# Eight cores, one transformer layer: contiguous token runs of four lengths in place of equal interleaved shares

**Profile.** How to read it: one execution, slowest core, us unless ns; L and a number is a source line. 1 busy time by engine, 2 the same in 40 slices (tenths; PEclk the granted TensorE clock), 3 DMA queues, 4 the chain that set the end, 5 groups by cost and what they waited for, 6 DMA issues and landing times.

```text
span 2415.8 us, 37559 instructions; the slowest of 8 cores (2400.9 to 2415.8 us)
## 1 busy us (share of the span) xinstructions
PE 2329.7 (96%) x14535; PEld 1215.8 (50%) x14720; DVE 914.4 (38%) x1611; ACT 574.7 (24%) x752; POOL 91.8 (4%) x192
## 2 busy tenths in 40 slices
PE   4999999999999999999999999999999999999998
PEld 2444444444444444777777644444444444444443
DVE  6334456555555570555555376111111111001134
ACT  3000221212111101577777633001001101000012
POOL 1000000000000000100000000010000000000000
PEclk9999999999999999999999999999999999999999
DMA  9983422323222134944241732484434344264545
GB/s 240 178 117 76 130 90 89 100 62 101 77 85 79 49 81 116 226 116 121 102 123 72 159 140 105 87 140 81 76 71 86 71 73 84 63 98 75 79 78 218
DMA packets 95660, 254.57 MB, mean 105 GB/s; under 512 B 9088, under 2 KB 58368, under 8 KB 83200
## 3 DMA queue, kind: packets, MB, share of 16 engines
q0 software_dynamic: 24768, 102.77, 25.5%
q1 hardware_dynamic: 70720, 149.39, 19.6%
HBM read 300.23 MB, written 54.66 MB: 147 GB/s over the span
## 4 chain that ended last, share of the span: by engine, by line
PE 84%; DVE 5%; DMA 5%; SPq 2%; issue 2%; ACT 1%; DVEq 0%; ACTq 0%; POOL 0%; POOLq 0%
PE psA L458 8%; PE psB L458 7%; PE psD L470 7%; PE psC L470 7%; PE psE L485 4%; PE psE L605 3%; PE psA L620 3%; PE psD L611 3%; PE psA L605 3%; PE psB L611 3%; PE psE L611 3%; PE psC L605 3%; PE psA L611 3%; PE psB L605 3%; PE psE L620 3%; PE psB L620 3%
## 5 line engine op out<-in xcount | busy, mean ns | idle before, releaser
L458 PE MATMUL psA<-lnT,wk_sb 128*128 128x512 bf16 x1004 | 231.7, 383 | 7.6 <-ACT lnT L664 6.7
L470 PE MATMUL psD<-wv_sb,lnT 128*128 128x512 bf16 x999 | 230.5, 381 | 4.9 <-ACT vout L672 3.4
L470 PE MATMUL psC<-wv_sb,lnT 128*128 128x512 bf16 x1004 | 230.6, 381 | 3.3 <-ACT vout L672 2.3
L458 PE MATMUL psB<-lnT,wk_sb 128*128 128x512 bf16 x1001 | 228.0, 379 | 1.2
L458 PEld LDWEIGHTS psA<-lnT,wk_sb 128*128 128x128 bf16 x1024 | 100.9, 99 | 129.3 <-issue 11.8
L470 PEld LDWEIGHTS psD<-wv_sb,lnT 128*128 128x128 bf16 x1024 | 100.2, 98 | 123.3 <-issue 6.2
L470 PEld LDWEIGHTS psC<-wv_sb,lnT 128*128 128x128 bf16 x1024 | 100.0, 98 | 121.5 <-issue 5.0
L458 PEld LDWEIGHTS psB<-lnT,wk_sb 128*128 128x128 bf16 x1024 | 100.1, 98 | 120.4
L680 ACT ACTIVATE esb<-psA 128x1024 bf16<-128x1024 f32 x144 | 147.2, 1022 | 56.0 <-PE psA L501 55.6
L680 ACT ACTIVATE esb<-psB 128x1024 bf16<-128x1024 f32 x144 | 147.2, 1022 | 49.0 <-PE psB L501 48.5
L485 PE MATMUL psE<-lnq,wq_sb 128*128 128x512 bf16 x480 | 130.4, 382 | 1.1 <-ACT vout L672 1.1
(11 more groups left out here) (160 smaller groups left out, 2874.8 us busy)
## 6 DMA issues: line engine op xcount, KB each, us to landing
xt<-xk SPq DMA_DIRECT2D x24, 1024.0 KB, 6.1
gsb<-wg POOLq DMA_DIRECT2D x44, 512.0 KB, 5.3
usb<-wu POOLq DMA_DIRECT2D x44, 512.0 KB, 7.2
dsb<-wd POOLq DMA_DIRECT2D x44, 512.0 KB, 6.4
vsb<-v_scr SPq DMA_DIRECT2D x8, 2064.0 KB, 17.8
k_scr<-kout SPq DMA_DIRECT2D x128, 128.0 KB, 2.2
ksb<-k_scr SPq DMA_DIRECT2D x16, 1024.0 KB, 6.8
v_scr<-vout SPq DMA_DIRECT2D x117, 129.0 KB, 2.6
```

Source lines behind the costliest of these rows:

```text
L458: mm = pe.matmul(bank[ku % 4], wk_sb[:, i, dc, :], lnT[s % 2][:, dc, :], start=dc == 0, stop=dc == DC - 1)
L470: mm = pe.matmul(bank[4 + vu % 2], lnT[s % 2][:, dc, 128 * j:128 * (j + 1)], wv_sb[:, q, dc, :], start=dc == 0, stop=dc == DC - 1)
```

**Timings so far.**

| what | before |
|---|---|
| device time, median of three runs | 2427.45 us |
| span of the profiled execution, slowest core (core 2) | 2415.8 us |
| spans of the eight cores | 2400.9 to 2415.8 us |
| TensorE busy (PE) | 2329.7 us, 96% |
| VectorE (DVE) busy | 914.4 us, 38% |
| ScalarE (ACT) busy | 574.7 us, 24% |
| GpSimd (POOL) busy | 91.8 us, 4% |
| TensorE's share of the chain that ended last | 84% |
| mean granted TensorE clock, by core | 0.994 to 0.998 of full |

**Computes.**

```python
q, k, v = (split_heads(ln(x) @ W.T) for W in (Wq, Wk, Wv))     # 16 heads of 128
q, k = rope(q), rope(k)
scores = jnp.where(causal, q @ k.T / math.sqrt(128), -inf)
ctx = softmax(scores) @ v
x = x + ln(ctx @ Wo.T)
g = (ln(x) @ gate_w.T) * gate_s
u = (ln(x) @ up_w.T) * up_s
x = x + ln(((silu(g) * u) @ down_w.T) * down_s)
```

**Patch.** Each core of a batch element now owns one contiguous run of tokens: 1408, 1024, 896 or 768, in order of position. It computes keys and values only for tokens up to its run's end (11, 19, 26 or 32 tiles). The four runs have programs of their own, and every engine branches on the core number. A run's query tiles are put into blocks of two or three; one score matmul goes over all tiles of the block that see the key tile (up to 384 columns), only the diagonal tile is masked, and the query projection reads the normalized slices that are still in SBUF. Gate and up units are 512, 448 or 384 columns wide. The down products of the first three column chunks go through DRAM. The core of the diff:

```diff
+ROLES = [
+    dict(name="p", q0=0, nq=1408, slices=[4, 4, 3], blocks=[3, 3, 3, 2], half=384, sets=[6, 5]),
+    dict(name="q", q0=1408, nq=1024, slices=[4, 4, 3, 4, 4], blocks=[3, 3, 2], half=512, sets=[8]),
+    dict(name="r", q0=2432, nq=896, slices=[4, 4, 4, 4, 3, 4, 3], blocks=[3, 2, 2], half=512, sets=[7]),
+    dict(name="s", q0=3328, nq=768, slices=[4, 4, 4, 4, 4, 4, 4, 4], blocks=[3, 3], half=512, sets=[6]),
+]
...
+class Role:
+    def make_groups(self, blocks):
...
+            halves, used = [], self.half
+            for kt in range(last + 1):
+                seen = [t for t in tiles if self.q0 + 128 * t + self.rows[t] > 128 * kt]
+                cols = end - 128 * seen[0]
+                if used + cols > self.half:
+                    halves.append([])
+                    used = 0
+                halves[-1].append((kt, seen, 128 * seen[0], cols, used))
+                used += cols
+            for i in range(0, len(halves), 2):
+                self.groups.append((k, halves[i:i + 2]))
...
-                    for i in range(8):
-                        t, kt = PAIRS[8 * g + i]
-                        lo = max(0, 32 * (kt - 4 * t)) if b >= 2 else 0
-                        mm = pe.matmul((psA, psB)[b % 2][:, 128 * i + lo:128 * (i + 1)],
-                                       ksb[h % 2][:, 128 * kt:128 * (kt + 1)],
-                                       qT[h % 3][:, 128 * t + lo:128 * (t + 1)], start=True, stop=True)
+                for i, units in enumerate(r.groups[g][1]):
+                    for kt, _, q, cols, used in units:
+                        lo = 512 * i + used
+                        mm = pe.matmul((psA, psB)[b % 2][:, lo:lo + cols], r.ksb[h % 2][:, 128 * kt:128 * (kt + 1)],
+                                       r.qT[h % 3][:, q:q + cols], start=True, stop=True)
...
+                for t, kt, col, mask, opens, ends in r.pairs[g]:
...
+                    mm = pe.matmul(bank[4 + block % 2][0:n, lo:lo + 129], r.esb[b % 4][:, col:col + n],
+                                   r.vsb[(h // 2) % 2][:, kt, h % 2, :], start=opens, stop=ends,
+                                   skip_group_check=True)
...
+            for b in range(r.ngr * H):
+                act.wait_ge(sc_mm, b + 1)
...
+                if len(used) == 2 and used[0] == used[1]:
+                    act.activation(out[:, :, 0:used[0]], pairs[:, :, 0:used[0]], AF.Exp, scale=SCALE
+                                   ).then_inc(exp_done, 1)
+                else:
+                    for i, w in enumerate(used):
+                        ex = act.activation(out[:, i, 0:w], pairs[:, i, 0:w], AF.Exp, scale=SCALE)
+                    ex.then_inc(exp_done, 1)
...
+            for k, (c, t) in enumerate(r.down_units[:3 * r.nt]):
+                sp.wait_ge(d_ev, k + 1)
+                sp.dma_start(out=vd_scr[t, 0:r.rows[t], c], in_=r.vd[k % 4][0:r.rows[t]]).then_inc(vd_st[k % 4], 16)
...
+        def by_core(engine, program):
+            core = engine.partition_id()
+            with engine.If(core % 4 <= 1):
+                with engine.If(core % 4 == 0):
+                    program(engine, roles[0])
+                with engine.Else():
+                    program(engine, roles[1])
+            with engine.Else():
+                with engine.If(core % 4 == 2):
+                    program(engine, roles[2])
+                with engine.Else():
+                    program(engine, roles[3])
```

More of the change, by code:

```diff
@@ L84, in build_nc @@
         ident = e(nc.sbuf_tensor("ident_s", [128, 128], BF16))
-        bst = [e(nc.sbuf_tensor(f"bst{i}", [128, 4, 6], F32)) for i in range(8)]
+        bst = [e(nc.sbuf_tensor(f"bst{i}", [128, 4, 6], F32)) for i in range(NT_MAX)]
         mv = [e(nc.sbuf_tensor(f"mv{i}", [128, 2], F32)) for i in range(2)]
         rs = [e(nc.sbuf_tensor(f"rs{i}", [128, 2], F32)) for i in range(2)]
[L88 to L92, removed]
@@ L95, in build_nc @@
[L95 to L101, removed]
@@ L102, in build_nc @@
[L102 to L136, removed]
@@ L137, in build_nc @@
-        yd = at("yd", [128, D], F32, 160)
+        mask_sb = e(nc.sbuf_tensor("mask_sb", [128, 3, 128], BF16))
+        roles = [Role(nc, **r) for r in ROLES]
         psA = e(nc.psum_tensor("psA", [128, 1024], F32))
@@ L212, in build_nc @@
         d_ev = sem("d_ev")
+        vd_st = [sem(f"vd_st{i}") for i in range(4)]
+        yt_ld = [sem(f"yt_ld{i}") for i in range(2)]
         d_var = sem("d_var")
@@ L240, in build_nc @@
[L240 to L265, removed]
@@ new lines, in tensor_program, with queries, scores, values @@
+        def tensor_program(pe, r):
+            pe.wait_ge(mask_ld, 16)
+            pe.wait_ge(scales_ld, 48)
+            ku = vu = 0
+            for kind, s, i in r.steps:
+                if kind == "T":
+                    pair = 4 if i < 8 and i % 2 == 1 else 6
+                    before = i - 2 if i <= 8 else i - 1
+                    pe.wait_ge(x_norm, i + 1)
+                    for half in range(2):
+                        if before >= 0:
+                            pe.wait_ge(ln_cp, 2 * before + half + 1)
+                        b16 = bank[pair + half].bitcast(BF16)
+                        for f in range(8):
+                            fc = 128 * (8 * half + f)
+                            tr = pe.transpose(b16[:, 128 * f:128 * (f + 1)],
+                                              r.xbf[i % 2 if i < 8 else 0][:, fc:fc + 128], ident[:])
+                        tr.then_inc(x_tr, 1)
+                if kind == "K":
+                    w = 128 * r.slices[s]
+                    if s == 0:
+                        pe.wait_ge(wk_ld[i], 16)
+                    if i == 0:
+                        pe.wait_ge(ln_cp, 2 * (r.first_tile[s] + r.slices[s]))
+                    if ku >= 4:
+                        pe.wait_ge(k_read, ku - 3)
+                    for dc in range(DC):
+                        mm = pe.matmul(bank[ku % 4][:, 0:w], r.wk[:, i, dc, :], r.lnT[s % 2][:, dc, 0:w],
+                                       start=dc == 0, stop=dc == DC - 1)
+                    mm.then_inc(k_mm, 1)
+                    ku += 1
+                if kind == "V":
+                    j, q = divmod(i, 4)
+                    if s == 0:
+                        pe.wait_ge(wv_ld[q], 16)
+                    pe.wait_ge(ln_cp, max(2 * (r.first_tile[s] + j + 1), 16))
+                    if vu >= 2:
+                        pe.wait_ge(v_cp, vu - 1)
+                    for dc in range(DC):
+                        mm = pe.matmul(bank[4 + vu % 2], r.lnT[s % 2][:, dc, 128 * j:128 * (j + 1)],
+                                       r.wv[:, q, dc, :], start=dc == 0, stop=dc == DC - 1)
+                    mm.then_inc(v_mm, 1)
+                    vu += 1
+            def queries(u, first, last):
+                h, k = divmod(u, r.nc)
+                s, lo, w, _ = r.chunks[k]
+                if first == 0:
+                    pe.wait_ge(wq_ld[h], 16)
+                    if h == 0 and s < r.ns - 2:
+                        pe.wait_ge(ln_ld, 32)
+                    if u >= 2 * r.nc:
+                        pe.wait_ge(q_read, u)
+                    elif u >= 4:
+                        pe.wait_ge(q_read, u - 3)
+                for dc in range(first, last):
+                    src = r.lnS[:, dc, 0:w] if s < r.ns - 2 else r.lnT[s % 2][:, dc, lo:lo + w]
+                    mm = pe.matmul(bank[Q_BANK[u % 4] if u < 2 * r.nc else 7][:, 0:w], r.wq[:, h, dc, :], src,
+                                   start=dc == 0, stop=dc == DC - 1)
+                if last == DC:
+                    mm.then_inc(q_mm, 1)
+            def scores(b):
+                h, g = divmod(b, r.ngr)
+                if g == 0:
+                    pe.wait_ge(ksb_ld[h % 2], 16 * (h // 2 + 1))
+                    pe.wait_ge(q_rope, r.nc * (h + 1))
+                if b >= 2:
+                    pe.wait_ge(exp_done, b - 1)
+                for i, units in enumerate(r.groups[g][1]):
[3 more added lines that the diff above has]
+                                       r.qT[h % 3][:, q:q + cols], start=True, stop=True)
+                mm.then_inc(sc_mm, 1)
+            def values(b):
+                h, g = divmod(b, r.ngr)
+                k = r.groups[g][0]
+                block = r.nb * h + k
+                if g == 0:
+                    pe.wait_ge(vsb_ld[(h // 2) % 2], 16 * (h // 4 + 1))
+                pe.wait_ge(exp_done, b + 1)
+                masked = r.nmask * h + sum(len(m) for m in r.masks[:g])
+                for t, kt, col, mask, opens, ends in r.pairs[g]:
+                    if opens and block >= 2:
+                        pe.wait_ge(ctx_tok, block - 1)
+                    if mask is not None:
+                        masked += 1
+                        pe.wait_ge(mask_done, masked)
+                    n = r.rows[t]
+                    lo = 144 * (t - r.block_tiles[k][0])
```

(236 more changed lines are left out.)

1089 lines of the change are left out of this document (638 added, 451 removed).

**Forecast.** TensorE was taken to bound every stage, the 768-token cores ending last: keys and values 963, attention 434, then 88 + 460 + 239, sum 2184 us; with about 12 above the span 2195 us, range 2160 to 2250.

**Effect.** The edit saved 7.4% of the run time.

The kernel takes 2246.52 us (median of four runs, 2243.19 to 2249.63) against 2427.45 us before: the ratio is 0.9257, with a 95% interval from 0.9239 to 0.9274. It is faster by 7.4%. The prediction was 2195 us, with a range of 2160 to 2250 us, so the time lies at the upper end of the range, 51 us above the likeliest case. Every time and ratio here is of executions in which neither die was slowed; one of four before the change, at 2825.31 us, is therefore left out.

A forecast was written before the change was run, and what follows sets the result against it.

The forecast's parts named there:

- The core that ends last: Whole kernel: each run summed by itself; the 768-token cores end last, with a span of 2184 us.
- All four sums: Whole kernel, by run: 768 tokens 2184 us, 896 about 2115, 1408 about 2090, 1024 about 1990.
- Stages scaled by tokens and columns: 768-token cores: keys and values stay at 963 us; output projection 88, gate and up 460, down and tail 239.
- waits 15: Attention of the 768-token cores: 15 us of waits, beside value matmuls 183, scores 153 and queries 83, together 434 us.
- exponentials that might stretch attention: Attention, 768-token cores: 480 exponentials need 385 of 434 us; some 30 us more where no query matmuls fill the gap.
- The feared case: Attention: score, exponential and value matmuls stop overlapping, 730 us, kernel about 2490 us; slower had chance 0.04.
- the rest shrinks to three quarters: 768-token cores after attention: output projection, gate and up, and down shrink with the tokens to 88 + 460 + 239 us.
- The run of 1408 tokens: Whole span of the 1408-token cores: about 2090 us, by the same terms as the 768-token run.
- The price of 0.064 us for a narrow matmul: Attention: half of 0.129 us a pair in the old stage; 2832 value matmuls at this price make 183 us.
- From span to device time: Whole kernel: timed runs lie about 12 us above the span, so 2184 us becomes 2195.

**Why the prediction was right, and where its sum was off.**

The main cause of the measured gain is that the core which needs the keys and values of all 4096 tokens now owns 768 tokens in place of 1024. On it output projection, gate and up, and down went from 117 + 613 + 315 = 1045 us to 88 + 480 + 238 = 806 us, attention grew from 408 to 477 us, keys and values took 965 us in place of 963: 168 us less, which is the fall of the span from 2416 to 2248 us. The tokens that it gave up went to cores that stop earlier in the keys and values: the 1408-token core is done with them at 356 us. With runs of 1024 tokens each, and all else of the change kept, the kernel took 2593.8 us.

- **The core that ends last.** The prediction summed each run by itself and named the 768-token cores. That held: 2248 us against 2204, 2143 and 2042 us for the other runs. All four sums were short, those of the 896- and 1024-token cores by 28 and 52 us (2115 and 1990 forecast).
- **Stages scaled by tokens and columns.** Output projection (88 us forecast, 88 measured) and down (239 and 238, although three quarters of the old 315 us are 236) held. Keys and values came to 965 us for 963 partly by luck: the first transposes started at 33 us in place of 18, which no term had, and the delay was made up along the stage.
- **Attention: the term "waits 15" failed.** The sum had 434 us, the chip took 477. On VectorE the 2.9 us rotation of a query chunk stood ahead of the diagonal masks of a head's last group, and in 14 heads the value matmuls waited 2.4 us for them, 33 us in all, against 11.6 us before the change. Around nine of these waits TensorE's granted clock was 0.83 over 10 us, around the other five it stayed at 1.00. With the rotation issued four groups earlier on these cores, the wait was gone and attention took 439 us. The Trainium skill, page "TensorE: Matmul & The Clock Gate", section "Why this matters for your kernels", asks for no long idle gaps between bursts of matmuls, since the clock then drops; here nine of the 14 waits of 2.4 us came with the lower clock and five did not.
- **ScalarE was near, but not the pace.** The prediction widened its range by some 30 us for exponentials that might stretch attention. One took 811 ns, as forecast at about 0.8 us. With a third of the exponentials left out on these cores attention fell by 21 us and the mask waits stayed; each group with a query matmul still took 0.88 us. So the time stayed within the range by luck: the room left for exponentials was used up by waits for masks and weights. The feared case in which score, exponential and value matmuls run one after the other (730 us of attention) did not come. The Trainium skill, page "ScalarE: Activation LUTs", section "What ACT_TABLE_LOAD costs", gives an activation with immediate scale and bias 186 ns and 0.833 ns a column, which makes 826 ns by the page as an estimate; the trace has 811.
- **Gate and up: the step "the rest shrinks to three quarters" missed by 20 us.** 460 us were forecast, 480 measured. Eleven loads of down weights were issued at once where the old kernel had eight, and a unit's weights are used up in three quarters of the time: the next gate and up weights came late, one wait of 14.4 us where it was 1.5 us before. Which of the two differences weighs more was not tried. With the loads spread over eleven units that wait was gone and the stage took 466 us.
- **The run of 1408 tokens: about 2090 us were forecast, 2204 measured.** Its query matmuls waited 84 us for the rotation of the chunk before, which has to leave the one PSUM bank that they share. No term of the sum had that wait; the other 30 us of the miss were not taken apart. It did not set the end.
- **The scores.** The price of 0.064 us for a narrow matmul held the old stage's waits; a clean stretch with narrow scores shows 0.057 us. With the score matmuls cut back to 128 columns attention took 10 us more, so scores over three tiles gave little of the gain.
- **From span to device time.** The prediction added 12 us, the distance between one profiled span and the median of other runs. After the change it is nothing: 2246.5 us beside a span of 2248.1. By luck this hid part of the miss: in spans the sum was 64 us short (2184 to 2248), in device time 51.

With both waits taken away, and the wait for the rotation on the 1408-token cores shortened, the kernel took 2193.4 us, and the 768-token core's span was 2189 us beside the forecast 2184.

**What to carry to other kernels.**

When unequal work is dealt out, add up each core's stages by themselves and keep the sums of all cores at hand: once the last core is mended, the next one ends only some tens of microseconds earlier. Scale a stage's pure rate, but look again at every queue that the stage shares: a burst of loads for a later stage can stand ahead of the weights that are needed next, and an instruction that was harmless in a queue (a rotation ahead of a mask) can stand in front of one that TensorE waits for. In a steady loop, finish side work well ahead of the group that needs the same engine at once.

**What the runs showed of the hardware that was not expected.**

Behind the branch on the core number the programs start later. The first transfer of the sync engine is issued at 1.06 us before the change, and after it at 2.81 us on core 0, 5.96 on core 1, 6.02 on core 2 and 12.55 on core 3 (timelines, first line before, core 2, the others after, cores 0 and 3):

```profile
1.06 0.38 SPq L282 DMA_DIRECT2D xs<-xk  x1
```

```profile
2.81 0.39 SPq L444 DMA_DIRECT2D p_xs<-xk  x1
```

```profile
12.55 4.61 SPq L444 DMA_DIRECT2D s_xs<-xk  x1
```

The first transposes of core 3 start at 33 us where they started at 18. At the first value matmuls core 3 is still 11 us behind (86.2 us against 74.8). Keys and values end at 965 us against 963 all the same, so the rest was regained later in the stage; a part of it is waits of value matmuls for the cast of the values before them, 5.7 us before the change and none after it. Why the four programs start so differently was not tried, nor whether the branch itself is the cause.

The other surprise is the clock: equal waits of 2.4 us came with the lower clock in nine heads of 14, and waits of 2.2 us in four of 14 with shorter exponentials. What decides it, these runs do not show.
